# Up products of 512 columns for two pairs of an expert, and three experts split between the start and the end

## The diff under test

Two pairs of one expert are taken as one step. Their `xh`, `xl` and transposes hold 512 columns, so the up products are 24 products of 512 columns per step, in place of 48 of 256, into two PSUM tensors of two banks each (`up1`, `up3`). A fifth pair is a step of its own, 256 columns wide. The two down products of a step run in the next step, one behind w1's products and one behind w3's. `xh` and `xl` have no second half any more: their k = 0 part is rewritten once w3's k = 0 products are done (`k0_done`). SiLU, gating and the splits work on one pair at a time, with a second `act` buffer. Results come three pairs behind the transposes.

Two pairs of experts 0, 1, 2 and of 3 run early. The other two pairs of experts 0 to 2, and their fifth pairs, follow expert 31, so that these three experts' weights are loaded and split twice.

```diff
-AHEAD = 2
-EARLY = 3
+EARLY = 4
+BEHIND = 3
+QUAD = 2 * PAIR
@@ GpSimd
-                    elif t == 3:
-                        pool.wait_ge(z_stored, 16 * A_PAIRS)
-                        add_pair(0)
...
-            def all_added(e):
-                for slot in range(PAIRS):
-                    pool.wait_ge(added[slot], adds_done(e, slot))
-                pool.wait_ge(added[PAIRS], fifth_adds(count.fifths_now()))
+            def all_landed(*values):
+                for buf, value in enumerate(values):
+                    if not is_zero(value):
+                        pool.wait_ge(added[buf], value)
+                hold(added[PAIRS], fifth_adds(count.fifths_now()))
             def section(e, w_slot):
-                def body(slot):
-                    add_pair(slot, slot == PAIRS)
-                    if slot == 0:
-                        all_added(e)
-                slots(pool, count, body)
-            add_pair(1)
+                for buf in range(3):
+                    add_pair(buf)
+                all_landed(32 * (e - 2), 32 * (e - 2), 32 * (e - 1), 32 * (e - 2))
+                add_pair(3)
+                with pool.If(count.next_flag() > 0):
+                    add_fifth()
+            pool.wait_ge(z_stored, 16 * A_PAIRS)
             add_pair(2)
-            for n in range(EARLY):
-                pool.wait_ge(added[n], 32)
             add_pair(3)
+            pool.wait_ge(added[2], 32)
+            hold(added[3], 32)
             add_pair(PAIRS)
...
+            add_pair(0)
+            pool.wait_ge(added[0], 32)
+            hold(added[PAIRS], 32)
+            add_pair(1)
+            add_pair(2)
+            pool.wait_ge(added[1], 32)
+            hold(added[2], 64)
+            add_pair(3)
+            with pool.If(count.next_flag() > 0):
+                add_fifth()
             expert_loop(pool, section)
...
+            n = 32 * (E - 3)
             add_pair(0)
-            all_added(E)
-            with pool.If(fifth_of_0 > 0):
-                add_pair(PAIRS, True)
             add_pair(1)
-            pool.wait_ge(added[1], adds_done(E + 1, 1))
-            hold(added[PAIRS], fifth_adds(count.fifths_now()))
-            with pool.If(fifth_of_1 > 0):
-                add_pair(PAIRS, True)
+            with pool.If(behind[0] > 0):
+                add_fifth()
+            all_landed(n + 32, n + 32, n + 32, n + 32)
             add_pair(2)
-            pool.wait_ge(added[2], adds_done(E + 1, 2))
-            pool.wait_ge(added[PAIRS], fifth_adds(count.fifths_now()))
+            all_landed(n + 32, n + 32, n + 64, n + 32)
+            add_pair(3)
+            with pool.If(behind[1] > 0):
+                add_fifth()
+            all_landed(n + 32, n + 32, n + 64, n + 64)
+            add_pair(0)
+            all_landed(n + 64, n + 32, n + 64, n + 64)
+            add_pair(1)
+            with pool.If(behind[2] > 0):
+                add_fifth()
+            all_landed(n + 64, n + 64, n + 64, n + 64)
+            add_pair(2)
+            all_landed(n + 64, n + 64, n + 96, n + 64)
+            add_pair(3)
+            add_pair(0)
+            all_landed(n + 96, n + 64, n + 96, n + 96)
@@ TensorE
+            def up_part(dst, n, wts, k, width):
+                for m in range(KD):
+                    out = dst[:, m * QUAD:m * QUAD + width]
+                    high = wts[:, 2 * n, k, m * P:m * P + P]
+                    low = wts[:, 2 * n + 1, k, m * P:m * P + P]
+                    mm(out, high, xh[:, k, 0:width], start=(k == 0), stop=False)
+                    mm(out, low, xh[:, k, 0:width], start=False, stop=False)
+                    ins = mm(out, high, xl[:, k, 0:width], start=False, stop=(k == KD - 1))
+                return ins
+            def step(w, w_before, loads, pairs=2, halves=(True, True), w2_ready=None):
+                q, n = count.now(), count.steps_now()
+                width = pairs * PAIR
+                made = n * 2 + A_PAIRS
+                pe.wait_ge(xh_ready, made + 1)
+                pe.wait_ge(xl_ready, made + 1)
+                pe.wait_ge(silu_ready, q + A_PAIRS)
+                up_part(up1, 0, w_hl[w], 0, width)
+                pe.wait_ge(xh_ready, made + 2)
+                pe.wait_ge(xl_ready, made + 2)
+                up_part(up1, 0, w_hl[w], 1, width).then_inc(h1_ready, 1)
+                if loads:
+                    look_ahead(loads, made + 2)
+                if w2_ready is not None:
+                    splits_ready(w2_ready, 3)
+                if halves[0]:
+                    down_of(q, 2, w_hl[w_before])
+                pe.wait_ge(act_ready, q + A_PAIRS)
+                up_part(up3, 1, w_hl[w], 0, width).then_inc(k0_done, 1)
+                up_part(up3, 1, w_hl[w], 1, width).then_inc(h3_ready, 1)
+                if halves[1]:
+                    down_of(q, 1, w_hl[w_before])
+                count.next(pairs)
```

More of the change, by code:

```diff
@@ L80, in build @@
         raw = sb("raw", [P, 3, KD * D])
-        rows = [sb(f"rows{n}", [P, GT, ROW]) for n in range(SLOTS)]
+        rows = [sb(f"rows{n}", [P, GT, ROW]) for n in range(SLOTS - 1)]
         xh = sb("xh", [P, KD, GN], F32R)
@@ L135, in build @@
             state_hl = sb_first("state_hl", [P, GN])
[L136 to L137 removed]
+            rows.append(sb_first("rows3", [P, GT, ROW], F32))
+        y_more = [sb(f"y_more{n}", [P, 2 * D]) for n in range(2)]
+        meta = sb("meta", [P, 10, 2, 1 + E])
+        act_more = sb("act_more", [P, KD * PAIR])
         flags = sb("flags", [1, E], I32)
@@ L318, in region, with expert_loop, fills, y_uses @@
             return slice(i * PAIR, i * PAIR + PAIR)
[L320 to L334, removed]
+        def expert_loop(eng, section, until=E):
+            with eng.Fori(0, until // 2 - 2) as i:
+                section(i * 2 + 4, 0)
+                section(i * 2 + 5, 1)
+        def fills(e):
+            return e, e, e + 1, e - 1
+        def y_uses(e):
+            return 32 * (e - 3), 32 * (e - 3), 32 * (e - 2), 32 * (e - 2)
         def fifth_adds(fifths):
             return 32 * fifths + 32
-        def adds_before(e, slot):
-            return adds_done(e - (slot == 0), slot)
         class PairCounter:
             def __init__(self, eng, name):
[L347 to L350, removed]
+                self.eng = eng
+                self.pairs, self.steps, self.fifths = (eng.alloc_register(f"{name}_{n}")
+                                                       for n in ("pairs", "steps", "fifths"))
+                for r in (self.pairs, self.steps, self.fifths):
+                    eng.reg_mov(r, 0)
                 self.flags, self.flag = eng.alloc_register(name + "_flags"), eng.alloc_register(name + "_flag")
-                self.behind = [eng.alloc_register(f"{name}_behind{e}") for e in range(2)]
+                self.behind = [eng.alloc_register(f"{name}_behind{e}") for e in range(BEHIND)]
             def load_flags(self):
@@ L378, in fifths_now, with steps_now, next @@
                 return self.eng.snap(self.fifths)
-            def next(self, slot):
-                self.eng.reg_add(self.pairs, self.pairs, 1)
-                if slot == PAIRS:
-                    self.eng.reg_add(self.fifths, self.fifths, 1)
-        def slots(eng, count, body):
-            for slot in range(PAIRS):
-                body(slot)
-            with eng.If(count.next_flag() > 0):
-                body(PAIRS)
+            def steps_now(self):
+                return self.eng.snap(self.steps)
+            def next(self, pairs):
+                self.eng.reg_add(self.pairs, self.pairs, pairs)
+                self.eng.reg_add(self.steps, self.steps, 1)
+                if pairs == 1:
+                    self.eng.reg_add(self.fifths, self.fifths, 1)
         @block.sync
@@ L532, in _ @@
             store_zeros(3)
-            sp.wait_ge(scattered[2], ALL_SCATTERED)
+            load_raw(3, 2)
+            load_raw(4, 0)
+            load_raw(4, 1)
+            store_zeros(4)
             sp.wait_ge(scattered[3], ALL_SCATTERED)
             sp.wait_ge(counts_ready, 3)
[L536 to L539, removed]
-                section(e)
[L541 to L549, removed]
+            sp.reg_add(taken, taken, 4)
+            sp.reg_add(transposed, transposed, 4)
+            load_rows(3, 2, 0, zeros_too=True)
+            load_rows(3, 3, 1)
+            load_raw(4, 2)
+            with sp.Fori(3, E - 2) as e:
+                section(e)
+            section(E - 2, raw_of=0)
+            section(E - 1, 0, 1)
             fifth = is_fifth(0)
@@ L618, in add_pair, with add_fifth @@
                         bounds_check=token_bound, oob_is_err=False, compute_op=ALU.add).then_inc(added[buf], 16)
-                count.next(PAIRS if fifth else 0)
+                pool.reg_add(count.pairs, count.pairs, 1)
+            def add_fifth():
+                add_pair(PAIRS)
+                pool.reg_add(count.fifths, count.fifths, 1)
             for g in range(GROUPS):
```

(180 more changed lines are left out.)

296 lines of the change are left out of this document (130 added, 166 removed).

## What the kernel has to compute

```python
xn = layernorm(x)                                        # x (4, 2048, 256), 8192 tokens
c = xn @ W_in + b_in; embed, state_in = c[..., :256], c[..., 256:]
gate = sigmoid(c @ W_g + b_g)                            # 8 channels
states = scan(lambda s, g, si: g * s + (1 - g) * si)     # along each sequence
s = concat([embed, states]) @ W_out + b_out
# mixture of 32 experts of 256 x 256, 4 per token, at most cap = 1280 tokens per expert
w, idx = gate_top4(softmax(xn @ wg.T), best 4 groups of 8)
for e in range(32):                                      # xe: the tokens sent to expert e
    h = silu(xe @ w1[e]) * (xe @ w3[e])
    y[tokens of e] += (h @ w2[e]) * weight               # scatter-add
z = silu(xn @ sw1) * (xn @ sw3) @ sw2                    # shared expert
out = x + s * silu(y + z)
```

## The kernel as it stood

| | |
|---|---|
| runs | 1120.19, 1124.29, 1130.54 us |
| median | 1124.29 us |
| the profiled execution | 1130.09 us, span 1128.2 us |
| mean granted clock of TensorE | 0.953 of full speed |
| TensorE busy | 977.7 us (87%) |
| VectorE busy | 793.6 us (70%) |
| GpSimd busy | 757.1 us (67%) |
| ScalarE busy | 584.0 us (52%) |

### Profiler output for the unedited kernel

The page is one execution under the profiler, slowest core; times in us unless marked ns, Lnnn a source line. Parts: engine busy times, 40 slices in busy tenths (PEclk is TensorE's granted clock), DMA queues, the critical chain, the costliest instruction groups (busy, mean ns, idle before and its releaser), DMA issues.

```text
span 1128.2 us, 29434 instructions
## 1 busy us (share of the span) xinstructions
PE 977.7 (87%) x7998; PEld 949.3 (84%) x7998; DVE 793.6 (70%) x2552; ACT 584.0 (52%) x1114; POOL 757.1 (67%) x600
## 2 busy tenths in 40 slices
PE   6788878878888789999999999999999999999500
PEld 4777777777877789999999999999999999999500
DVE  5777767777777467767776776777767777676458
ACT  4668768768886334444444444444444444444132
POOL 1177777777777765767677667657666676666685
PEclk9799999999999999999999999999999999999855
DMA  9933433333334878787777887888978888786479
GB/s 278 298 132 134 145 131 135 135 138 134 140 136 151 249 165 174 145 178 153 164 152 153 161 178 144 156 187 147 195 146 163 179 158 185 146 187 128 54 244 364
DMA packets 163267, 190.20 MB, mean 169 GB/s; under 512 B 19545, under 2 KB 152962, under 8 KB 163202
## 3 DMA queue, kind: packets, MB, share of 16 engines
q0 software_dynamic: 55872, 79.89, 36.8%
q1 hardware_dynamic: 106704, 109.52, 33.1%
q10 hardware_dynamic: 626, 0.01, 0.0%
HBM read 87.21 MB, written 105.79 MB: 171 GB/s over the span
## 4 chain that ended last, share of the span: by engine, by line
PE 62%; issue 10%; DVE 9%; DMA 6%; ACT 5%; POOL 5%; SPq 1%; DVEq 0%; POOLq 0%; ACTq 0%
PE h L743 12%; PE h L745 11%; PE h L744 11%; PE yb L761 6%; PE yb L763 6%; PE yb L762 6%; PE xt L727 5%; POOL y_sum L616 3%; POOL slot_rows L635 2%; DMA y_sum<-y_more,y_idx 2%; DVE s_all L1590 2%; DVE s_all L1587 2%; DMA y_sum<-yw,y_idx 1%; ACT rows L970 1%; DMA slot_rows<-rows 1%
## 5 line engine op out<-in xcount | busy, mean ns | idle before, releaser
L616 POOL DMA_INDIRECT y_sum<-y_more,y_idx x220 | 355.2, 1615 | 197.7 <-issue 135.0
L743 PE MATMUL h<-xh,w_hl 128*128 (+1 forms) x1392 | 412.1, 296 | 12.4 <-DVE w_hl L1260 7.5
L745 PE MATMUL h<-xl,w_hl 128*128 (+1 forms) x1392 | 396.4, 285 | 0.0
L744 PE MATMUL h<-xh,w_hl 128*128 (+1 forms) x1392 | 394.9, 284 | 0.0
L635 POOL DMA_INDIRECT slot_rows<-rows,dest_idx x256 | 258.2, 1008 | 114.5 <-issue 72.7
L743 PEld LDWEIGHTS h<-xh,w_hl 128*128 128x128 f32 x1392 | 266.3, 191 | 14.9 <-issue 13.7
L1043 ACT ACTIVATE acth<-act 128x512 fp32r<-128x512 f32 x174 | 109.7, 631 | 320.1 <-PE yb L763 298.4
L744 PEld LDWEIGHTS h<-xh,w_hl 128*128 128x128 f32 x1392 | 266.7, 192 | 0.0
L745 PEld LDWEIGHTS h<-xl,w_hl 128*128 128x128 f32 x1392 | 266.5, 191 | 0.0
L1277 DVE TENSOR_TENSOR actl<-act,acth 128x512 fp32r<-128x512 f32 x174 | 120.5, 692 | 179.0 <-ACT acth L1043 178.9
L761 PE MATMUL yb<-w_hl,acth 128*128 128x256 f32 x696 | 198.1, 285 | 5.0 <-DVE y_more L1525 4.1
(11 more groups left out here) (222 smaller groups left out, 1413.4 us busy)
## 6 DMA issues: line engine op xcount, KB each, us to landing
rows<-slot_rows SPq DMA_DIRECT2D x143, 289.0 KB, 3.7
raw<-L_ffn_w SPq DMA_DIRECT2D x99, 256.0 KB, 3.5
slot_rows<-rows SPq DMA_DIRECT2D x47, 289.0 KB, 4.1
x_all<-L_attn_x SPq DMA_DIRECT2D x16, 512.0 KB, 6.7
y_sum<-yw SPq DMA_DIRECT2D x32, 256.0 KB
out<-s_all SPq DMA_DIRECT2D x32, 256.0 KB, 6.0
slot_rows<-rows,dest_idx POOLq DMA_INDIRECT x256
y_sum<-y_more,y_idx POOLq DMA_INDIRECT x220
```

What stands on the lines that cost most here:

```text
L616: pool.indirect_dma_start(y_dram, bass.IndirectOffsetOnAxis(y_idx[:, buf, t:t + 1], 0), y_out[buf][:, t, :], None, bounds_check=token_boun ...
L743: mm(out, high, xh[:, k, cols], start=(k == 0), stop=False)
L744: mm(out, low, xh[:, k, cols], start=False, stop=False)
L745: ins = mm(out, high, xl[:, k, cols], start=False, stop=(k == KD - 1))
```

## Measured

New time over old: 1.0297, so slower.

| | before | after |
|---|---|---|
| median | 1123.43 us | 1157.84 us |
| range | 1120.09 to 1130.54, 10 runs | 1154.18 to 1160.31, 10 runs |
| ratio after / before, 95% interval | | 1.0297, 1.027 to 1.0324 |
| span of the profiled execution | 1128.2 us | 1157.3 us |
| last phase begins (first load of `y_sum`) | 1079.27 us | 1109.23 us |

The change makes the kernel 3% slower, 34 us. The profiled execution of the kernel before took 1130.09 us, more than its median, so the two traces show 29 us of the 34. The page of the kernel after: span, busy time, and the span in forty slices of 28.9 us.

The account below looks back on a forecast made before the run. The prediction took GpSimd's adds and waits for landing as the bound: +14 us for waits, +6 us for later first adds, some 8 us of slack against them, so +12 us, giving 1136 us, range 1116 to 1152 us.

Parts of the forecast that it names:

- the sum: Whole kernel: +14 us waits for landing, +6 us later first adds, some 8 us slack against them: +12 us.
- GpSimd's adds and waits set the loop: Expert phase: GpSimd's adds and wait per expert stay, so nearly all of TensorE's some 17 us saving becomes waiting for y buffers.
- GpSimd's 19.45 us per expert against TensorE's 18.8: Expert of four pairs: GpSimd's eight adds at about 1.88 us plus over 4 us idle need as long as TensorE or longer.
- a step of two pairs save 0.27 us: TensorE's loop: 24 x 0.011 us saved per two-pair step, some 17 us over 64 steps.
- 0.011 us of each 0.118: TensorE's products: time beside the 0.107 us for 256 columns, taken as paid only once per 512 columns.
- The other way that the prediction named: TensorE sets the loop: it gives back 20 to 30 us, ends take 14, near 1111 us; faster by over 1%: 0.12.
- Four more waits for landing: GpSimd at the start and behind expert 31: about four more waits at 3.3 to 4 us, +14 us.
- Later first adds: GpSimd at the start: results lag three pairs and first adds no longer precede the last scatters, +6 us.
- Slack of 8 us: GpSimd's slack where it had caught up with TensorE, some 8 us set against the added waits and later adds.

## Looking back

### Why the kernel got slower, and why the prediction was wrong

The main cause: the fifth pair of an expert with over 1024 tokens, which is a step of its own in the new kernel, takes TensorE 7.05 us in place of 4.71, and 14 experts have one. That is 33 us, where the medians differ by 34 and the two traces by 29. With the fifth pairs left out of both kernels, and half of GpSimd's adds left out so that TensorE is seen alone, the new kernel took 1050.6 us and the old one 1052.7; with the fifth pairs, 1152.3 and 1117.0. The step is long because the work between two of TensorE's stages (gate, high part, low part, weighted results) is that of a step of two pairs, while the products that should cover it are those of one: TensorE stands 1.51 us before the down products, and 0.40 us before the next step, since `xh` and `xl` have no second half any more. Making one high part sooner in this step took 0.67 us off the first wait and 9.1 us off the kernel. That the rest of the first wait and the 0.40 us would give as much in their turn is argued from the trace; no run takes them away.

The rest is small and nearly cancels: about 7 us of idle time for rows at the end and 3 us more before the last two down products, against 7 us that the 64 steps of two pairs save and 6.7 us less of lag of GpSimd behind TensorE at the end.

- Forecast: 1136 us, 1116 to 1152, slower. Measured: 1157.8 us. The direction held, by luck: it was forecast from waits of GpSimd, and came from fifth pairs, which the sum did not contain. The size did not hold: 12 us forecast, 34 measured.
- The prediction said that GpSimd's adds and waits set the loop, so that TensorE's time there turns into waiting. This step failed. I read GpSimd's 19.45 us per expert against TensorE's 18.8 as GpSimd being the bound. But in the kernel before, TensorE was busy without a gap from 430 to 900 us and idled 1.6 us of the 620 from 430 to 1050. GpSimd was the slower one in an expert of four pairs (19.7 us on average) and a little faster in one of five (23.1 us, where TensorE took 23.5), and by expert 31 it had fallen some 10 us behind; the five `y` buffers held that lag, and it came due once, at the end. With half of its adds left out, the kernel before got only 10 us faster (ratio 0.9911), and the distance to the kernel after stayed at 35 us.
- Because of that, the step of a fifth pair was not looked at. The prediction priced only the 64 steps of two pairs. That the fifth pair would be narrow, with one set of `xh` and `xl` and a chain made for two pairs, could be read from the diff; the chain's parts had their durations in the page before (gate 0.68 us, high part 0.63, low part 0.69).
- The prediction let a step of two pairs save 0.27 us, 17 us in all. It saves 0.11 us, 7 in all: a product of 512 columns comes every 0.234 us, two of 256 every 0.236. I took 0.011 us of each 0.118 as a fixed cost per product, but most of it grows with the columns. Undoing 16 of the 24 wide products made the step 0.11 us and the kernel 7.3 us longer, so it is a small gain, not none. The forecast wrote this gain off anyway, for the wrong reason.
- The other way that the prediction named, TensorE setting the loop and the kernel ending near 1111 us, had the bound right and the time wrong. It let the loop give back 20 to 30 us, more than the 17 of the prediction's own sum, and it too left out the fifth pairs.
- Four more waits for landing were to cost 14 us. Too much, as far as measured: leaving out three of the seven at the end gave 2.2 us, not clear of the noise, and its trace 6.4 us, where 10 were to be had. TensorE was late there, so GpSimd waited for results in part of them anyway.
- Later first adds were to cost 6 us. The start lost 4.8 us, near in size, but the cause was in part another: one fifth pair lies in it, with a wait of 2.15 us before its down products.
- Slack of 8 us was set against it. GpSimd's lag behind TensorE at the end did shrink, from 18.4 to 11.7 us; from expert 4 to expert 31 the kernel lost 8.7 us all the same, since the fifth pairs took more.
- Not foreseen: rows asked for behind weights at the end, 7.2 us of idle TensorE; asking for them first gave 5.6 us. Nor that two down products, not one, are left without cover at the very end, 5.7 us of idle time in place of 2.7; no run tests what that costs.

With three repairs together (rows asked for first, the high part made sooner, three waits for landing left out) the kernel took 1136.1 us, still 0.8% above the one before, which took 1127.3 us beside it.

On the pace of products, the Trainium skill, "TensorE: Matmul & The Clock Gate", section "Wait — 56ns, not 53.3ns?", gives the columns over 2.4 GHz plus about 2.5 ns for a warm product, and 215.7 ns for 512 columns. This trace doesn't agree in the total for its fp32r products, each with a weight load of its own: 118 ns at 256 columns and 234 ns at 512, at a granted clock of 1.00. It does agree that the fixed part is small: about 2 ns by these two.

### What to carry to other kernels

When work is batched into larger steps, price the odd step first: what is left over runs with the latency chain of the large step under half of the products, and here 14 such steps cost 33 us, where 64 good ones gave 7. Two engines that run at nearly the same pace are not told apart by comparing their periods in one kind of section; unload one of them in a run, or look which one is busy without gaps. A cost per instruction must be read at two sizes before a fusion is credited with it.

### What the runs showed of the hardware

A TensorE product of fp32r operands with its own weight load took 0.118 us at 256 columns and 0.234 us at 512, at full granted clock: 0.116 us for the added 256 columns, against 0.107 by 2.4 GHz. So hardly any of the time was fixed. The idle 7.2 us for rows were followed by a granted clock of 0.74 over the stretch from 1050 to 1070 us, and the down products from 1056.23 to 1058.58 us came 0.21 us apart in place of 0.118, the next six products of 512 columns 0.43 us apart in place of 0.234.
